# A transformer layer on eight cores: the order of every engine's work rewritten, the zero products placed anew

### What is the reference?

```python
xn = layernorm(x)
# attention
q, k, v = split(xn @ Wqkv)                     # 16 heads of 8
q, k = rope(q), rope(k)
attn = softmax(where(causal, q @ k.T / sqrt(8), min))
a = (attn @ v) @ Wproj
# product-key experts
q = (xn @ Wq).reshape(b, t, 2, H, 64)
sim = einsum('btphn,hkpn->pbthk', q, keys)     # two halves, 64 keys each
sc, ix = top_k(sim, 8)
scores, pk = top_k(sums of all pairs of sc, 8) # 8 of 64 pairs
w = silu(xn . down_embed[idx]) * softmax(scores)
e = sum of w * up_embed[idx]
# gated MLP, D 128 -> 512 -> 128
mlp = silu(xn @ Wg + bg) * (xn @ Wu + bu) @ Wd + bd
out = x + a + mlp + e
```

### What was edited?

Only the five order strings change: which task comes after which on each engine, and which PSUM banks the products of TensorE use. No task is added, removed or resized, so each engine has the same work. On GpSimd, `rs.1` now comes ahead of `q8`, and `iz`, `iw` and `vz` come later. On VectorE, `vy` moves behind `xv.1`, `rp.0` ahead of `sw.1`, and `v1.0` behind `tp.1`. On TensorE, `wu.2` and `fl.2` directly follow `wu.0`, both transposes come ahead of the projections, `qk.0` ahead of `su`, and `sm.2` and `sm.3` ahead of the first `sq`. The other `fl` and the whole-array products lie elsewhere among `mx`, `sc` and `pv`. The diff is whole but for its unchanged lines.

```diff
-wu.0@1 xt.0@3 wu.1@5 qk.1@3 xt.1@6 su@01 qk.0@4 qk.2@6 sm.0@3 sm.1@2 vm.0@4 gt.3@3 sq.1.0@6 sq.0.0@1 gt.1@2 gt.0@0
-mx.0.5@45 mx.0.3@23 sq.0.1@1 sm.2@6 mx.0.6@45 mx.0.7@01 sq.2.0@3 sq.0.2@6 sq.1.1@4 mx.0.8@23 mx.0.1@01 dn.2@5 up.0@6
-mx.0.4@45 mx.0.9@23 mx.0.0@01 sm.3@6 sq.1.2@5 dn.1@4 dn.3@3 vm.1@2 mx.1.7@01 mx.0.2@45 dn.0@6 sq.2.1@2 gt.2@5 mt.0@3
-mx.1.3@01 sq.1.3@6 mx.1.1@45 mx.1.6@01 sq.2.2@2 sq.2.3@3 mx.1.0@45 up.1@6 mx.1.8@01 mx.1.5@23 sc.0.1.0@45 up.2@6
-sc.0.0.0@45 mx.1.9@23 fl.0 fl.1 mx.1.2@01 sc.0.0.1@45 sq.0.3@6 sc.0.2.1@23 mx.1.4@45 sc.0.1.1@01 pv.0.0 mx.2.8@01
-mx.2.3@45 up.3@6 sc.0.2.0@23 mx.3.2@01 mt.1@6 pv.0.1 sc.0.3.0@45 mx.2.4@23 sc.0.4.1@01 wu.2@6 sc.0.3.1@45 fl.6
-mx.2.9@01 mx.2.5@23 sc.0.4.0@45 fl.4 fl.3 pv.0.2 mx.2.7@01 sc.1.0.0@45 pv.0.3 sc.1.0.1@23 mx.2.0@45 sc.1.1.1@01
-ac.0@6 mx.2.2@23 mx.2.6@45 sc.1.2.1@01 fl.5 pv.0.4 sc.1.1.0@01 mx.2.1@23 pv.1.0 sc.1.3.0@45 sc.1.3.1@01 mx.3.0@23
-fl.7 mt.2@5 ac.1 sc.1.2.0@01 mx.3.6@23 sc.1.4.1@45 fl.2 pv.1.1 sc.1.4.0@01 mx.3.5@45 pv.1.2 mx.3.3@23 sc.2.0.0@01
-sc.2.1.0@45 pv.1.3 sc.2.1.1@23 mx.3.7@01 pv.1.4 mx.3.4@45 sc.2.0.1@01 sl.0.1@2 sl.0.0@3 mx.3.9@45 sc.2.2.0@01 pv.2.0
-mx.3.1@23 mx.3.8@45 sc.2.2.1@01 pv.2.1 ac.3 sc.2.3.0@23 sc.2.4.0@45 mt.3@0 ac.2 ac.8.1 sc.2.3.1@01 pv.2.2
-sc.2.4.1@23 pv.2.3 sc.3.0.0@45 sc.3.0.1@01 ac.8.0 pv.2.4 sc.3.1.0@23 sc.3.2.1@45 sc.3.1.1@01 pv.3.0 sc.3.4.0@23
-sc.3.2.0@01 pv.3.1 sc.3.3.0@45 sc.3.3.1@01 pv.3.2 ct.0@3 ct.2@2 sc.3.4.1@01 pv.3.3 ct.3@5 pv.3.4 ct.1@2 ac.6
-sl.1.1@0 sl.1.0@2 ac.5 ac.7 ac.9.1 ac.9.0 ac.4
+wu.0@6 fl.2 wu.2@6 xt.0@6 xt.1@6 qk.1@0 qk.0@6 su@23 qk.2@1 sm.0@6 sm.1@0 vm.0@1 sm.2@6 sm.3@0 sq.1.0@2 sq.0.0@3
+gt.0@0 mx.0.7@23 mx.0.6@45 dn.2@6 sq.2.0@1 mx.0.3@23 sq.2.1@0 mx.0.9@45 sq.1.3@1 sq.0.2@0 sq.0.1@6 mx.0.5@45 mx.0.0@23
+dn.1@0 gt.2@6 mx.0.4@45 sq.1.1@0 mx.0.8@23 gt.1@6 mx.0.2@01 dn.0@4 mx.1.3@23 mx.0.1@01 dn.3@5 gt.3@6 mx.1.7@23
+mx.1.6@45 sq.2.3@0 vm.1@1 mx.1.8@23 sq.2.2@6 mx.1.0@45 mt.0@1 up.0@0 mx.1.4@23 mx.1.1@45 sq.1.2@1 up.1@6 fl.0
+mx.1.9@23 sc.0.1.0@01 mx.1.2@45 up.2@6 sc.0.0.1@01 fl.3 mx.1.5@23 sq.0.3@6 mx.2.8@45 sc.0.0.0@01 fl.4 mt.1@6
+sc.0.1.1@23 fl.1 mx.2.9@01 sc.0.2.0@45 pv.0.0 sc.0.2.1@23 mx.3.2@45 sc.0.3.0@01 pv.0.1 mx.2.0@23 mx.2.3@45 sc.0.4.0@01
+up.3@6 sc.1.0.1@23 mx.2.7@01 wu.1@6 sc.0.4.1@45 sc.0.3.1@23 mx.2.5@01 pv.0.2 mx.2.6@45 fl.7 sc.1.0.0@23 sc.1.1.1@01
+pv.0.4 mx.2.1@45 sc.1.1.0@23 ac.2@6 mx.2.2@01 sc.1.2.1@23 pv.0.3 mx.2.4@45 sc.1.3.1@23 sc.1.3.0@01 pv.1.0 sc.1.2.0@23
+mx.3.0@45 mt.2@0 ac.1 mx.3.6@23 fl.5 sc.1.4.1@45 mx.3.3@01 pv.1.1 mx.3.5@23 sc.1.4.0@45 pv.1.2 mx.3.7@01 sc.2.0.0@45
+fl.6 sc.2.1.0@23 pv.1.3 mx.3.4@45 sc.2.1.1@01 pv.1.4 sc.2.0.1@23 mx.3.8@01 sl.0.0@4 sl.0.1@5 mx.3.1@23 sc.2.4.1@01
+pv.2.0 mx.3.9@45 sc.2.4.0@01 pv.2.1 sc.2.2.0@23 sc.2.3.1@01 mt.3@4 pv.2.4 sc.2.2.1@23 sc.2.3.0@45 ac.3 ac.0
+sc.3.0.1@01 sc.3.0.0@23 pv.2.2 ac.8.0 sc.3.2.0@45 pv.2.3 sc.3.3.0@01 sc.3.2.1@23 sc.3.3.1@45 ac.8.1 pv.3.0 pv.3.2
+sc.3.4.1@23 sc.3.4.0@45 pv.3.3 ct.2@0 ct.0@1 sc.3.1.0@45 sc.3.1.1@23 ct.1@0 ac.6 ct.3@4 pv.3.1 pv.3.4 ac.4 sl.1.1@4
+sl.1.0@5 ac.7 ac.5 ac.9.1 ac.9.0
-ld.5 ld.3 sb Xt.0 pk Xt.1 pq Su qc.2 c0.1 Sm.0 c0.0 Vm.0 Sm.1 ea.1.0 ea.0.0 Sg.3 Sg.1 Sg.0 c0.2 ea.0.1 Sm.2 ea.2.0
-ea.0.2 ea.1.1 Sd.2 ui.0 ea.1.2 Sm.3 Sd.1 Vm.1 Sd.3 Sd.0 ea.2.1 Sg.2 Mt.0 be.0 ea.1.3 ea.2.2 be.2 ea.2.3 ln.0 ui.1
-ex.0.1.0 be.1 ui.2 ex.0.0.0 we.0.0 ex.0.0.1 ea.0.3 ex.0.1.1 ex.0.2.1 be.3 ln.2 we.0.1 ui.3 ex.0.2.0 Mt.1 ln.1 we.0.2
-ex.0.3.0 ex.0.4.1 ex.0.3.1 we.0.3 ex.0.4.0 we.1.0 ex.1.0.0 ex.1.0.1 ex.1.1.1 we.1.1 ln.3 ex.1.2.1 we.1.2 ex.1.1.0
-we.1.3 ex.1.3.0 ex.1.3.1 Mt.2 we.2.0 ex.1.2.0 ex.1.4.1 we.2.1 ex.1.4.0 we.2.2 ex.2.0.0 ex.2.1.0 ex.2.1.1 Yc.0.1
-Yc.0.0 ex.2.0.1 yl.0.1 we.2.3 yl.0.0 ex.2.2.0 ye.0.1 we.3.0 ex.2.2.1 ye.0.0 we.3.1 ex.2.3.0 Mt.3 ex.2.4.0 we.3.2
-ex.2.3.1 we.3.3 ex.2.4.1 ex.3.0.0 ex.3.0.1 ex.3.1.0 ex.3.1.1 ex.3.2.1 ex.3.2.0 ex.3.4.0 ex.3.3.1 ex.3.3.0 ex.3.4.1
-Yc.1.0 Yc.1.1 yl.1.1 ye.1.1 yl.1.0 ye.1.0
+ld.5 ld.3 sb Xt.0 Xt.1 pq pk Su qc.2 c0.1 Sm.0 Sm.1 c0.0 Sm.3 Sm.2 ea.1.0 ea.0.0 c0.2 Vm.0 Sg.0 ea.2.0 ea.2.1 Sd.2
+ea.0.2 ea.0.1 Sd.1 Sg.2 ea.1.3 ea.1.1 be.0 Sg.1 Sd.0 Sd.3 Sg.3 ln.0 Vm.1 ea.2.3 be.1 we.0.0 Mt.0 we.0.1 we.0.2 ea.2.2
+ea.1.2 ui.0 ui.1 ln.1 ex.0.1.0 ui.2 ex.0.0.1 be.2 ea.0.3 ex.0.0.0 Mt.1 ex.0.1.1 ex.0.2.0 ex.0.2.1 ex.0.3.0 ln.2 we.0.3
+be.3 ex.0.4.0 ui.3 ex.1.0.1 we.1.0 ex.0.4.1 ex.0.3.1 we.1.1 ex.1.0.0 ex.1.1.1 ex.1.1.0 we.1.2 ex.1.2.1 we.1.3 ex.1.3.1
+ex.1.3.0 ln.3 ex.1.2.0 Mt.2 we.2.0 we.2.1 ex.1.4.1 we.2.2 ex.1.4.0 ex.2.0.0 ex.2.1.0 ex.2.1.1 Yc.0.0 Yc.0.1 ex.2.0.1
+yl.0.0 yl.0.1 we.2.3 ex.2.4.1 ye.0.1 we.3.0 ex.2.4.0 ye.0.0 ex.2.2.0 Mt.3 ex.2.3.1 we.3.1 we.3.2 ex.2.2.1 ex.2.3.0
+ex.3.0.1 ex.3.0.0 ex.3.2.0 we.3.3 ex.3.2.1 ex.3.3.1 ex.3.3.0 ex.3.4.0 ex.3.4.1 ex.3.1.0 ex.3.1.1 Yc.1.1 Yc.1.0 yl.1.1
+yl.1.0 ye.1.1 ye.1.0
-z0 vy st.0 st.1 xv.0 xv.1 rp.1 sw.1 rv.1 rp.0 sw.0 rv.0 v1.1 v1.0 tp.0 sw.2 tp.1 bs.0 mr.0.5 mr.0.3 mr.0.6 mr.0.7
-tp.2 mr.0.8 mr.0.1 mr.0.4 bs.1 mr.0.9 mr.0.0 tp.3 bs.2 mr.0.2 ng.0 mr.1.7 bs.3 mr.1.3 lo.0 mr.1.1 mr.1.6 zs.0 mr.1.0
-zs.2 mr.1.5 mr.1.8 mr.1.9 mr.1.2 kp.0.0 mr.1.4 zs.1 ng.1 mr.2.8 mr.2.3 zs.3 mr.3.2 lo.1 kp.0.1 mr.2.4 kp.0.2 mr.2.9
-mr.2.5 mr.2.7 kp.0.3 mr.2.0 kp.1.0 mr.2.2 mr.2.6 mr.2.1 kp.1.1 ng.2 mr.3.0 ci.0 lo.2 kp.1.2 kp.1.3 mr.3.6 mr.3.5
-mr.3.3 kp.2.0 ci.1 mr.3.7 mr.3.4 kp.2.1 mr.3.9 kp.2.2 mr.3.1 mr.3.8 ng.3 kp.2.3 yd.0.1 ci.2 lo.3 kp.3.0 kp.3.1
-yd.0.0 kp.3.2 kp.3.3 ci.3 ge.0 ge.2 ge.3 ge.1 yd.1.1 yd.1.0 Ot
+z0 st.0 st.1 xv.0 xv.1 vy rp.1 rp.0 sw.1 rv.1 sw.0 rv.0 v1.1 tp.1 v1.0 sw.2 tp.0 tp.2 bs.1 mr.0.7 mr.0.6 mr.0.3 mr.0.9
+tp.3 mr.0.5 mr.0.0 bs.0 mr.0.4 mr.0.8 mr.0.2 bs.2 mr.1.3 mr.0.1 ng.0 zs.0 mr.1.7 mr.1.6 mr.1.8 mr.1.0 zs.1 lo.0 mr.1.4
+mr.1.1 kp.0.0 mr.1.9 mr.1.2 mr.1.5 zs.2 ng.1 mr.2.8 bs.3 lo.1 mr.2.9 kp.0.1 mr.3.2 kp.0.2 mr.2.0 mr.2.3 mr.2.7 zs.3
+kp.0.3 mr.2.5 mr.2.6 kp.1.0 kp.1.1 mr.2.1 mr.2.2 mr.2.4 kp.1.2 ng.2 kp.1.3 mr.3.0 lo.2 mr.3.6 mr.3.3 mr.3.5 mr.3.7
+kp.2.0 mr.3.4 kp.2.1 mr.3.8 kp.2.2 mr.3.1 mr.3.9 ci.1 ng.3 kp.2.3 yd.0.0 lo.3 kp.3.0 ci.2 kp.3.1 yd.0.1 kp.3.2 ci.0
+kp.3.3 ci.3 ge.2 ge.1 ge.0 ge.3 yd.1.1 yd.1.0 Ot
-sz iz pm e8 iw k8 rs.0 q8 rs.1 vz xo.0 xo.1 rq.2 ss.0.0 cd.0 ra.2 df.0 w1.2 cd.1 ss.0.1 ss.0.2 rb hu.0 cd.2 df.1
-cd.3 df.2 df.3 bi.0 hu.1 hu.2 ss.0.3 bi.2 hu.3 bi.1 hs.0.1 ss.1.0 ss.1.1 hs.0.2 ss.1.2 hs.0.3 ss.1.3 bi.3 ss.2.0
-hs.1.1 ss.2.1 ss.2.2 cl.0 hs.1.2 ss.2.3 hs.1.3 ss.3.0 cl.1 hs.2.1 ss.3.1 hs.2.2 ss.3.2 ss.3.3 hs.3.1 hs.2.3 hs.3.2
-cl.2 hs.3.3 cl.3
+sz e8 pm rs.0 k8 rs.1 q8 xo.0 xo.1 vz rq.2 iz cd.1 ra.2 w1.2 iw cd.0 ss.0.0 ss.0.1 rb df.1 ss.0.2 cd.2 df.0 bi.0 df.2
+hu.0 cd.3 hu.1 hu.2 ss.0.3 bi.1 ss.1.0 df.3 hs.0.1 ss.1.1 hs.0.2 ss.1.2 ss.1.3 ss.2.0 hs.1.1 hs.0.3 bi.2 ss.2.1 ss.2.2
+hu.3 hs.1.2 hs.1.3 ss.2.3 bi.3 hs.2.1 ss.3.0 ss.3.1 hs.2.2 ss.3.2 hs.2.3 hs.3.1 ss.3.3 cl.1 cl.0 hs.3.2 hs.3.3 cl.2
+cl.3
-ld.0 ld.1 ld.2 ld.6 ld.4 ld.9 lm ld.7 ld.8 ld.10 ld.11 nr.0.0 nr.0.1 nr.1.1 nr.1.0 nr.2.1 nr.2.0 nr.3.0 nr.3.1 so
+ld.0 ld.1 ld.2 ld.6 ld.4 ld.9 lm ld.7 ld.8 ld.10 ld.11 nr.0.0 nr.0.1 nr.1.0 nr.1.1 nr.2.0 nr.2.1 nr.3.1 nr.3.0 so
```

### What did one profiled run look like?

How to read it: one execution, slowest core, us unless ns; L and a number is a source line. 1 busy time by engine, 2 the same in 40 slices (tenths; PEclk the granted TensorE clock), 3 DMA queues, 4 the chain that set the end, 5 groups by cost and what they waited for, 6 DMA issues and landing times.

```text
span 117.4 us, 3064 instructions; the slowest of 8 cores (115.4 to 117.4 us)
## 1 busy us (share of the span) xinstructions
PE 110.5 (94%) x1258; PEld 65.1 (55%) x1258; DVE 94.2 (80%) x186; ACT 79.7 (68%) x132; POOL 63.2 (54%) x94
## 2 busy tenths in 40 slices
PE   5987899799999999999999999999999999999990
PEld 2432736345745656544555674755556866476980
DVE  5687949999999879799999999999799999024321
ACT  4436517586644487698899788879798889984500
POOL 8389206768926300273299474677749689800000
PEclk9999959999999999999999999999999999999998
DMA  2999970000000000000000000000000000000002
GB/s 57 244 278 301 259 274 6 3 0 3 6 0 3 0 6 6 0 0 6 0 3 8 0 6 0 0 11 0 0 6 0 3 11 0 6 0 0 6 0 89
DMA packets 2494, 4.69 MB, mean 40 GB/s; under 512 B 432, under 2 KB 1072, under 8 KB 2480
## 3 DMA queue, kind: packets, MB, share of 16 engines
q1 hardware_dynamic: 2064, 3.84, 10.5%
q10 hardware_dynamic: 416, 0.66, 2.6%
HBM read 4.17 MB, written 0.26 MB: 38 GB/s over the span
## 4 chain that ended last, share of the span: by engine, by line
PE 72%; DVE 16%; POOL 4%; DMA 3%; issue 2%; ACT 0%; POOLq 0%
PE ybank L1081 15%; PE banks L1050 10%; PE banks L1014 8%; PE banks L1116 8%; PE banks L999 7%; DVE pmax L844 4%; DVE parts L832 4%; PE banks L1032 3%; DMA consts<-in_consts 3%; PE banks L1061 3%; PE banks L951 3%; DVE xn L799 2%; PE banks L1097 2%; PE banks L953 2%; PE banks L955 2%; PE ybank L932 2%
## 5 line engine op out<-in xcount | busy, mean ns | idle before, releaser
L844 DVE TENSOR_REDUCE pmax<-banks 128x2 f32<-128x1024 f32 (+1 forms) x40 | 47.7, 1219 | 4.1 <-PE banks L1032 2.2
L697 ACT ACTIVATE pT<-banks 128x896 f32<-128x896 f32 (+1 forms) x40 | 36.0, 938 | 5.3 <-PE banks L1061 5.0
L574 POOL TENSOR_TENSOR ssum<-sim 128x512 f32<-128x512 f32 x16 | 18.5, 1161 | 11.4 <-DVE wsum L879 11.4
L1081 PE MATMUL ybank<-pT,vaug 128*32 128x512 f32 (+7 forms) x256 | 19.8, 413 | 0.0
L1014 PE MATMUL banks<-ks,qs 24*128 24x512 f32 (+2 forms) x96 | 17.5, 435 | 0.2 <-DVE pmax L844 0.2
L1050 PE MATMUL banks<-qs,ks 26*128 26x64 f32 (+7 forms) x128 | 17.4, 354 | 0.0
L879 DVE SCALAR_TENSOR_TENSOR wsum<-ssum,best,wsum 128x512 f32<-128x512 f32 x16 | 16.3, 1032 | 0.0
L1050 PEld LDWEIGHTS banks<-qs,ks 26*128 26x128 f32 x128 | 9.7, 182 | 8.6 <-ACT pT L697 4.0
L1014 PEld LDWEIGHTS banks<-ks,qs 32*128 32x128 f32 (+1 forms) x96 | 7.8, 182 | 8.2 <-issue 3.4
L999 PE MATMUL banks<-xnT,ffn_in 128*128 128x512 f32 x24 | 12.3, 614 | 0.0
L740 ACT ACTIVATE wsum<-ssum,wbias 128x512 f32<-128x512 f32 x16 | 11.6, 722 | 1.0 <-POOL ssum L574 0.9
(11 more groups left out here) (115 smaller groups left out, 186.2 us busy)
## 6 DMA issues: line engine op xcount, KB each, us to landing
ffn_in<-in_ffn_in SPq DMA_DIRECT2D x1, 768.0 KB, 9.7
ffn_out<-in_ffn_out SPq DMA_DIRECT2D x1, 640.0 KB, 10.2
pT<-in_x SPq DMA_DIRECT2D x2, 256.0 KB, 4.1
pT<-in_rope ACTq DMA_DIRECT2D x1, 512.0 KB, 7.7
pT<-in_rope SPq DMA_DIRECT2D x1, 512.0 KB, 9.3
simw<-in_simw SPq DMA_DIRECT2D x1, 384.0 KB, 8.4
res<-in_own SPq DMA_DIRECT2D x1, 256.0 KB, 10.2
out<-res SPq DMA_DIRECT2D x1, 256.0 KB, 2.1
```

What stands on the lines that cost most here:

```text
L574: g.tensor_tensor(ssum[:, m % NSS, :, :], s[:, h, 0:XI].unsqueeze(2).to_broadcast([P, XI, NKEYS]), s[:, RH + h:RH + h + 1, :].to_broadcast ...
L697: a_.activation(pT[:, q % NPT, heads[0]:heads[-1] + 1, 0:cols.shape[2]], cols, ACT.Exp, scale=SCALE)\
L844: v.tensor_reduce(dst, pair(("mx", h, k)).rearrange("p b (s w) -> p b s w", w=wd), axis=AX.X, op=ALU.max).then_inc(out_sem, 1)
L1081: ins = t_.matmul(ybank[VS * j:VS * (j + 1), q0:TQ], vaug[:, kt, v0:v0 + VS], pT[:, q % NPT, j, at:at + TQ - q0], start=task == PV_FIRST[s ...
```

### What were the times without the change?

| | before |
|---|---|
| median of 3 runs | 119.41 us (118.79 to 119.47) |
| profiled execution, slowest core, span | 117.4 us |
| spans of the 8 cores in it | 115.4 to 117.4 us |
| TensorE (PE) busy | 110.5 us, 94% |
| VectorE (DVE) busy | 94.2 us, 80% |
| ScalarE (ACT) busy | 79.7 us, 68% |
| GpSimd (POOL) busy | 63.2 us, 54% |
| chain that ended last | PE 72%, DVE 16%, POOL 4%, DMA 3% |

### What was expected?

It took TensorE and VectorE as nearly full from about 28 us on, with slack only in the opening chain; gains of 3 to 4 us less VectorE's added work gave 119.4 - 2.1 = 117.3 us, range 115.3 to 119.8 us.

### Did it help?

The edit cost 0.97% of the run time.

| | before | after |
|---|---|---|
| median (6 runs each) | 119.59 us | 120.38 us (120.31 to 120.78) |
| ratio | | 1.0097, 95% interval 1.0053 to 1.0141 |
| profiled execution, slowest core, span | 117.4 us | 118.6 us |
| spans of the 8 cores in it | 115.4 to 117.4 us | 117.3 to 118.6 us |
| median span of all cores at full clock, all executions | 115.7 us | 118.1 us |

"At full clock" means here a core whose mean granted TensorE clock in that execution was 0.995 or more; the metric is the slowest core, which before was usually one of the others. The column of before in the fifth and sixth lines is from the 14 executions that ran beside the experiments, 8 cores each (the median is from the first of their two sets; it was 115.8 us in the second). A run is a row of `mx` and `sc` tasks with nothing else between them; the last two lines are counted in the order strings.

What follows compares the result with a forecast made beforehand.

Steps and rivals of the forecast that it cites:

- The power, the normalizing and the query projection come sooner: Opening: second-half power about 1.2 us sooner, normalizing 1 us from later clearing, query projection ahead of key-weight products; 3 to 4 us together.
- VectorE takes a part of it back: Opening: VectorE clears its half of the value tensor (1 to 2 us), one more top-8 (1.1 us); 4.22 us of splits stay.
- The maxima start "about 2 us sooner": End of the opening: gains of 3 to 4 us less VectorE's added work let the maxima start about 2 us sooner.
- carry to the end, since TensorE and VectorE are both nearly full behind it: From the maxima to the end: the earlier start carries through as both engines are nearly full, giving 117.3 us.
- Ten new waits of 0.3 us, or half clock, for 120.8 us: Rival, middle: PSUM-bank waits or small products at half clock eat the gain, 120.8 us; slower by over 1% given 0.15.

### Why the forecast of 117.3 us was wrong

**The main cause of the result.** The changed kernel is slower because its TensorE, which is nearly always busy from 28 us to the end in both, needs 94.6 us from its first product for the maxima to the end, where the old order needed 91.8 us for the same 1176 products; it starts on them only 0.8 us sooner. Of these 2.8 us TensorE was busy 1.8 us longer (90.2 against 88.4 us) and idle 1.0 us longer (4.4 against 3.4 us). Over all executions, cores at full clock took 118.1 us where they had taken 115.7.

**Where it was busy longer.** The products for the maxima and the scores use 24 to 32 rows, two groups of them at a time. Two neighbours on different halves of the array run together: 0.45 us passed from their start to the next product's, where one alone took 0.42 us. A whole-array product between them ends that. The new order has 44 runs of such products where the old had 37, 14 tasks alone where the old had 6, and 25 neighbouring pairs on different halves where the old had 32. With seven zero products of the old kernel set between products on different halves, and nothing else changed, cores at full clock took 118.4 us, 2.7 us more than the old kernel beside them; in the profiled execution it was 2.5 us behind the opening, 0.36 us for each of the seven. The Trainium skill, "TensorE: Matmul & The Clock Gate", section "Part 3: Packing small matmuls — row/col tiling", says that products on different row groups run concurrently and that a weight load overlaps running products only where its row group differs. The trace agrees with the first by the 0.45 us. With the second goes the idle time of the weight loader ahead of the small products, 6.2 us before and 11.1 us after.

**Where it was idle longer.** Three waits account for the 1.0 us, and the old order had only one, of 0.17 us: 0.4 us at 25 us for ScalarE to copy the values out of a bank, 0.42 us at 63 us for VectorE to take maxima out of one, and 0.2 to 0.5 us at 96 us, on most cores for the DMA that brings the negated maxima of the last group.

**What is shown and what is not.** That breaks between products on different halves cost TensorE time is shown, by the seven zero products above. That the new order loses by it is shown for a part. With five of its zero products moved by one or two places, so that 44 runs became 39 and nothing else changed, cores at full clock took 116.95 us, 1.15 us less. But only one of the five had parted different halves; its place won 0.53 us. Another won 0.30 us, three won nothing, and 0.32 us came from the wait at 63 us, which was gone. So the number of runs is no price list: per run the change was 0.23 us here and 0.45 us with the seven. The rest of the busy time fits the runs broken by real whole-array products, above all from 30 to 50 us. There, separating five pairs in the old kernel cost 4.1 us on cores at full clock; the reverse, rejoining them in the new kernel, was not tried. So that part is supported, not isolated. The other two waits are read from the trace, and no run took them away.

**The power, the normalizing and the query projection come sooner.** Right in direction, and near in size against the core that was read: the power started at 7.21 us, 1.25 us sooner; the normalizing of the second half took 1.13 us, not 2.31; the projection ran at 12.1 to 14.1 us at full clock, not until 16.4. Between the medians of all cores the power came only 0.8 us sooner.

**VectorE takes a part of it back.** Under-sized: it took all of it back. Its memset took 1.79 us there and the one more top-8 about 1 us, and from 20 us to the first maxima it had no gap in either kernel. It took the first maxima at 24.7 us before, the median of the seven cores that kept the clock, and at 24.8 us after. One rope sum took 2.64 us beside GpSimd's rope product where it takes 0.69 alone, but it had taken 2.35 us on seven of the eight cores before, so little of that is new.

**The maxima start "about 2 us sooner": this was read from a core that had lost the clock.** This is the first step that failed. The profile before shows the slowest core, and that core had a granted clock of 0.75 from 15 to 20 us and started its maxima at 26.31 us. The seven others of the same execution kept the clock there, started at 24.2 to 25.7 us and ended at 115.4 to 117.0 us, with the old order. Against them the new opening brings the maxima no sooner. What it did win is that no core loses the clock in it: 23 of 112 cores of the old kernel had a mean clock under 0.99, and none of 48 of the new one. In 12 of 14 executions of the old kernel the slowest core was one of these. The median of the slowest core's span was 117.7 us, and that of the slowest core at full clock 116.4 us, so holding the clock was worth about 1.2 us. Against it stands that the slowest core of the changed kernel took 118.6 us, 2.2 us more than 116.4. That leaves about 0.9 us; the medians of the times differ by 0.8 us.

**It was to "carry to the end, since TensorE and VectorE are both nearly full behind it".** This is the step that turned the sign. It took the time behind the opening as fixed by the work, since no task was added; it grew by 2.8 us. A full TensorE is just where an order can lose: its busy time is no constant of the tasks (90.2 against 88.4 us for the same products), and "busy" also counts a product of 24 rows that has the array for itself. Nor does a nearly full engine rule out new waits.

**Ten new waits of 0.3 us, or half clock, for 120.8 us.** The forecast's rival came near the time, in part by luck. New waits there were, but three with 1.0 us in all and not ten with 3 us; the larger part was TensorE's longer busy time, which the rival did not have. The clock never fell. VectorE waited 3.0 us longer ahead of the maxima (6.3 against 3.3 us on one core), but it was busy 4.1 us less and had room for most of it.

### What carries over to other kernels?

Before reading a slowest core's profile as the kernel's, look at the other cores' clocks: an order change should be priced on a core that kept its clock, and what the change does to the clock on top of that. Then take a point up to which the engine that sets the pace has done the same work in both orders, and compare its busy and its idle time from there on separately. Where products of a quarter of the rows share the array, count the neighbours on different halves that a whole-array product parts (here 0.36 us each as the mean of seven, and 0.53 us at the one place measured by itself), and set fillers between neighbours that would not run together anyway. Then check the clock again, since the same filler a few places away may no longer hold it.

### What did the runs show of the hardware?

- Eleven zero products of 0.22 us, laid between 48 and 80 us, hold the clock. Without them it fell to 1.2 GHz on 15 of the 16 profiled cores, at 52 to 66 us, and the kernels took 133.79 and 135.46 us. TensorE was shown busy for at least nine tenths of nearly every slice ahead of the fall, much of it with products of 24 to 32 rows. "TensorE: Matmul & The Clock Gate" of the Trainium skill, section "Part 1: The HAM clock gate", says that the clock follows how busy TensorE has been; here a TensorE busy by the profile, for a large part with narrow products, did not keep it.
- It is a matter of places, not of numbers: with as many zero products as before, moved by up to some 5 us, all 32 cores lost some of the clock and 21 had a mean under 0.95; moved by one or two tasks, 2 of 32 lost it.
- A clock lost in the middle cost one core 17 us (134.1 against 117 us for its neighbours in the same execution), a lost one in the opening about 1.7 us (117.4 us, the median of the cores with a mean clock under 0.99, against 115.7).
